# A graph convolution and an attention layer: two score chunks in turn with the products of two chunks

**Profile.** One profiled execution on the slowest core, in us unless ns is written; L12 is line 12 of the kernel. 1 busy time (PEld: TensorE's weight loads), 2 busy tenths in 40 slices (PEclk: granted clock), 3 DMA queues, 4 the chain that ended last, 5 costly groups with the idle time before them and its releaser, 6 DMA issues.

```text
span 1208.1 us, 22226 instructions
## 1 busy us (share of the span) xinstructions
PE 1172.8 (97%) x6266; PEld 999.5 (83%) x6266; DVE 810.7 (67%) x1384; ACT 496.5 (41%) x741; POOL 600.5 (50%) x1086
## 2 busy tenths in 40 slices
PE   7999999999999998999999999999999999999985
PEld 7888888888888876888888888888888888888864
DVE  6766556656655885767667767767767767767764
ACT  6533433433332762443443343343343343343341
POOL 0277777777778520343444444444444444443443
PEclk9999999999999999999999999999999999999997
DMA  8666676676664688799899899789898789888872
GB/s 263 217 218 222 231 226 216 222 234 213 223 231 150 174 236 213 199 215 208 189 210 213 192 216 206 200 219 205 201 214 217 194 213 211 200 211 210 205 168 50
DMA packets 153000, 249.33 MB, mean 206 GB/s; under 512 B 16560, under 2 KB 111536, under 8 KB 152976
## 3 DMA queue, kind: packets, MB, share of 16 engines
q1 hardware_dynamic: 148416, 236.58, 75.2%
q0 software_dynamic: 4560, 12.46, 3.2%
HBM read 160.89 MB, written 20.97 MB: 151 GB/s over the span
## 4 chain that ended last, share of the span: by engine, by line
PE 55%; DVE 1%; issue 1%; POOL 1%; DMA 0%; ACT 0%; SPq 0%; ACTq 0%; DVEq 0%; POOLq 0%
PE o_bank L581 18%; PE o_bank L583 9%; PE s_pair L410 9%; PE s_pair L412 9%; PE s_pair L411 9%; DVE pT_split L806 0%; DMA dealt<-scores 0%; POOL pT_split L1174 0%; PE t_bank L569 0%; ACT pT_split L753 0%; DVE pT L958 0%; DVE scores L936 0%; SPq L364 0%; POOL normed L1119 0%; DVE pT_last L958 0%
## 5 line engine op out<-in xcount | busy, mean ns | idle before, releaser
L581 PE MATMUL o_bank<-rhs_split,pT_split 128*128 128x512 f32 x1024 | 366.4, 396 | 10.7 <-DVE pT_split L806 6.4
L1174 POOL TENSOR_TENSOR pT_split<-pT,pT_split 128x512 fp32r<-128x512 f32 x126 | 163.2, 1295 | 375.9 <-ACT pT_split L753 375.1
L473 PE MATMUL o_bank<-rhs_split,a_split 128*128 128x512 f32 x1024 | 321.7, 395 | 0.0
L583 PE MATMUL o_bank<-rhs_split,pT_split 128*128 128x256 f32 x1024 | 288.4, 282 | 0.0
L753 ACT ACTIVATE pT_split<-pT 128x512 fp32r<-128x512 f32 x252 | 145.4, 624 | 328.0 <-DVE pT L958 323.7
L581 PEld LDWEIGHTS o_bank<-rhs_split,pT_split 128*128 128x128 f32 x1024 | 193.5, 189 | 58.8 <-POOL pT_split L1174 12.7
L476 PEld LDWEIGHTS o_bank<-rhs_split,a_split 128*128 128x128 f32 x1024 | 192.4, 188 | 45.5
L679 ACT ACTIVATE a_split<-a_raw 128x1024 fp32r<-128x1024 f32 x128 | 135.5, 1061 | 207.8 <-DMA a_raw<-in_adjT 161.9
L806 DVE TENSOR_TENSOR pT_split<-pT,pT_split 128x512 fp32r<-128x512 f32 x126 | 128.8, 1022 | 118.9 <-ACT pT_split L753 118.9
L410 PE MATMUL s_pair<-x1T_split,z_tile 128*128 128x512 f32 x512 | 206.8, 404 | 1.7 <-DVE row_max_of L936 1.0
L958 DVE STREAM_TRANSPOSE pT<-dealt 128x1024 f32<-128x1024 f32 x126 | 156.5, 1242 | 74.3 <-DMA dealt<-scores 69.4
(11 more groups left out here) (111 smaller groups left out, 1081.2 us busy)
## 6 DMA issues: line engine op xcount, KB each, us to landing
a_raw<-in_adjT SPq DMA_DIRECT2D x128, 512.0 KB, 6.0
adj_ring<-in_adj SPq DMA_DIRECT2D x128, 512.0 KB, 5.3
dealt<-scores SPq DMA_DIRECT2D x512, 128.0 KB, 4.1
z_scratch<-z_stage SPq DMA_DIRECT2D x32, 256.0 KB, 3.2
z_tile<-z_scratch SPq DMA_DIRECT2D x32, 256.0 KB, 4.1
x_raw<-in_xT SPq DMA_DIRECT2D x8, 512.0 KB, 4.3
resid<-in_x SPq DMA_DIRECT2D x32, 128.0 KB, 2.3
x_scratch<-normed POOLq DMA_DIRECT2D x32, 128.0 KB, 2.3
```

The lines of the kernel that those rows point to most:

```text
L473: pe.matmul(o_bank[slot][:, :], a_split[:, slot, c, HI, cols], rhs_split[:, jt, :, :], start=(jt == 0), stop=False)
L581: pe.matmul(o_bank[slot][:, :], pT_split[:, piece % 4, HI, k, :], rhs_split[:, jt, :, :], start=(jt == 0), stop=False)
L583: done = pe.matmul(o_bank[slot][:, D:2 * D], pT_split[:, piece % 4, LO, k, :], rhs_split[:, jt, HI, :], start=False, stop=(jt == TILES - 1))
L1174: pool.tensor_tensor(pT_split[:, PP * c % 4, LO], turned[:, 0:GT], pT_split[:, PP * c % 4, HI].bitcast(F32), ALU.subtract).then_inc(pT_lo_ ...
```

**Old kernel.**

| what | before |
|---|---|
| median of three runs | 1207.63 us |
| profiled execution, its span | 1209.78 us, 1208.1 us |
| TensorE busy in the span | 1172.8 us (97%) |
| VectorE, GpSimd, ScalarE busy | 810.7, 600.5, 496.5 us |
| attention, 700 to 1100 us: TensorE, VectorE, GpSimd, ScalarE busy | 400.0, 283.1, 169.3, 160.8 us |
| 450 to 490 us, where the attention starts: TensorE busy, granted clock | 34.8 of 40 us, 0.96 |
| 1160 to 1180 us: TensorE busy, granted clock | 14.5 of 20 us, 0.90 |
| 1180 to 1208 us: TensorE busy, granted clock | 14.8 of 28 us, 0.80 |
| waits of TensorE for pT_split, 440 to 560 us | 5.2 us in 2 waits, the longest 3.9 |
| waits of TensorE in 560 to 1180 us | 4.3 (GpSimd's pT_split, at 1177.5), 1.0 (an add), 0.5 |
| a hi and lo pair of products, start to start, after each long wait | 0.64 us for 5 and for 8 pairs, then 0.35 |
| mean of one: VectorE transpose, add, lo part; GpSimd lo part; ScalarE hi part, exp | 1.242, 1.215, 1.03; 1.295; 0.624, 1.141 us |

**Task.**

```python
def layer0(x, adj, W, b):
    return relu((adj @ x) @ W.T + b)

def layer1(x, spatial, edge, ...):
    q, k, v = x @ Wq.T + bq, x @ Wk.T + bk, x @ Wv.T + bv
    a = q @ k.T / sqrt(256) + spatial + edge
    return softmax(a, axis=-1) @ v

x = layernorm(x + layer0(x, adj, W, b))
x = layernorm(x + layer1(x, adj, adj, ...))
```

**Modification.** TensorE makes two score chunks and then the products of two chunks. Within the products all hi passes of the four pieces come first (each piece waits for its hi part alone), then all lo passes. The score matmuls read x1T_split in its stored order and write the bank permuted; adj is laid out for this by `bank_order` on the host. The add is done per bank, so two adds of half the size stand for each one, and the score waits for a bank and not for a pair. The row sums of a tile are moved behind all four score chunks of the next, in the last tiles behind the products of chunk 0. ScalarE, VectorE and GpSimd are reordered to match; GpSimd's Newton steps are parted from its row scaling and put ahead of its lo part of chunk 2. The first tile's adj chunks 2 and 3 have a place of their own and are loaded early, and the last two output tiles are stored by the SyncE queue.

```diff
     dealt = at("dealt", [P, DR, QUADS, AW], F32, R_WORK + 32 * KB)
+    adj_first = at("adj_first", [P, DR, SCW], F32, R_WORK + 32 * KB)
     pT = at("pT", [P, CT, P], F32, R_WORK + 40 * KB)
-    pT_last = [pT, at("pT_last", [P, CT, P], F32, R_WORK + 44 * KB)]
+    pT_last = [at("pT_last", [P, CT, P], F32, R_WORK + 44 * KB), pT]
...
             load_group(0, 0, False)
             load_group(0, 1, False)
+            load_adj(0, 0)
+            load_adj(0, 1)
             with sp.Fori(0, GROUPS // 2 - 1) as i:
                 for slot in range(2):
                     load_group(i + 1, slot, True)
                     store_z(i, slot)
...
             for slot in range(2):
                 sp.wait_ge(z_stored[slot], 16 * GT)
-            for slot in range(2):
                 sp.dma_start(z_tile[:, slot].bitcast(F32), z_dram[slot]).then_inc(z_loaded[slot], 16)
-            sp.wait_ge(x_added, TILES)
             for slot in range(2):
                 sp.wait_ge(x1b_stored[slot], 16 * TILES // 2)
+            for c in range(AR, SC):
+                sp.dma_start(adj_first[:, c - AR], adj[0][:, c * SCW:(c + 1) * SCW]).then_inc(adj_early[c - AR], 16)
+            sp.wait_ge(x_added, TILES)
             for slot in range(2):
                 sp.dma_start(resid[:, slot], x1b_dram[slot]).then_inc(x1b_loaded[slot], 16)
             store_z(GROUPS // 2 - 1, 0)
-            for c in range(AR, SC):
-                sp.wait_ge(s_ready, c - AR + 1)
-                load_adj(0, c)
-                if c == AR:
-                    store_z(GROUPS // 2 - 1, 1)
+            store_z(GROUPS // 2 - 1, 1)
             for c in range(AR):
-                sp.wait_ge(s_ready, SC + c - AR + 1)
+                sp.wait_ge(s_ready, 2 * (c + 1))
                 load_adj(1, c)
             for slot in range(2):
...
+            sp.wait_ge(ln_done, 2 * TILES - 1)
+            sp.dma_start(out[TILES - 2], normed[:, 0, :]).then_inc(last_stored, 16)
             sp.wait_ge(ln_done, 2 * TILES)
             sp.dma_start(out[TILES - 1], normed[:, 1, :]).then_inc(last_stored, 16)
-            sp.wait_ge(last_stored, 16)
+            sp.wait_ge(last_stored, 32)
...
-                need(pe, s_ready, SC * t + c - 1)
                 for b in range(2):
+                    need(pe, s_ready, SB * t + 2 * c + b - 3)
                     for h in range(HALVES):
-                        done = three_passes(s_bank[2 * (c % 2) + b],
+                        done = three_passes(s_bank[2 * (c % 2) + b].rearrange("p (a w j) -> p w a j", a=QUADS, j=S),
                                             lambda part: z_tile[:, slot, part, h, :],
-                                            lambda part: x1T_split[:, h, part, :].rearrange(
-                                                "p (c w a j) -> p c a w j", c=SC, w=WC, a=QUADS, j=S
-                                            )[:, c, b * QUADS // 2:(b + 1) * QUADS // 2, :, :],
+                                            lambda part: x1T_split[:, h, part, c * SCW + b * BANK:
+                                                                   c * SCW + (b + 1) * BANK]
+                                            .rearrange("p (w a j) -> p w a j", a=QUADS, j=S),
                                             h == 0, h == HALVES - 1)
-                done.then_inc(s_product, 1)
+                    done.then_inc(s_product, 1)
...
-            def attend(i, slot, c):
+            def attend(i, slot, c, chunks=1):
                 t = 2 * i + slot
                 if c == 0:
                     need(pe, o_read, t - 1)
-                chunk_ready(pe, t, c)
-                for piece in range(PP * c, PP * (c + 1)):
+                pieces = range(PP * c, PP * (c + chunks))
+                for piece in pieces:
+                    need(pe, pT_hi, HC * t + piece + 1)
                     for k in range(GT):
-                        jt = piece * GT + k
-                        pe.matmul(o_bank[slot][:, :], pT_split[:, piece % 4, HI, k, :], rhs_split[:, jt, :, :],
-                                  start=(jt == 0), stop=False)
+                        pe.matmul(o_bank[slot][:, :], pT_split[:, piece % 4, HI, k, :],
+                                  rhs_split[:, piece * GT + k, :, :], start=(piece == 0 and k == 0), stop=False)
+                for piece in pieces:
+                    need(pe, pT_lo_dve if piece % PP else pT_lo_pool, SC * t + piece // PP + 1)
+                    for k in range(GT):
                         done = pe.matmul(o_bank[slot][:, D:2 * D], pT_split[:, piece % 4, LO, k, :],
-                                         rhs_split[:, jt, HI, :], start=False, stop=(jt == TILES - 1))
+                                         rhs_split[:, piece * GT + k, HI, :], start=False,
+                                         stop=(piece == HC - 1 and k == GT - 1))
                     done.then_inc(pv_done, 1)
...
                 score(*ahead, 0)
-                attend(*behind, 2)
                 score(*ahead, 1)
-                attend(*behind, 3)
+                attend(*behind, 2, chunks=2)
+                score(*ahead, 2)
+                score(*ahead, 3)
                 move_sums(t, slot)
-                score(*ahead, 2)
-                attend(i, slot, 0)
-                score(*ahead, 3)
-                attend(i, slot, 1)
...
-                for c in range(SC):
+                for c in range(1, SC):
                     attend(i, 0, c)
+                attend(i, 1, 0)
                 move_sums(2 * i + 1, 1)
-                for c in range(SC):
+                for c in range(1, SC):
                     attend(i, 1, c)
...
                 exp(t, slot, 0)
-                for c in range(HC - PP, HC):
+                for c in range(2 * PP, 3 * PP):
                     pT_hi_part(t - 1, c)
-                for c in range(1, SC):
+                exp(t, slot, 1)
+                for c in range(3 * PP, HC):
+                    pT_hi_part(t - 1, c)
+                for c in range(2, SC):
                     exp(t, slot, c)
...
                 t = 2 * i + slot
-                dve.wait_ge(adj_loaded[c % AR], 16 * (SC // AR * t + c // AR + 1))
-                hold(dve, "vector", s_product, SC * t + c + 1)
-                dve.tensor_tensor_reduce(out=scores[:, slot, c * SCW:(c + 1) * SCW],
-                                         in0=s_pair[c % 2].rearrange("p b n -> p (b n)"),
-                                         in1=adj_ring[:, c % AR, :],
-                                         scale=1.0, scalar=-3.0e38, op0=ALU.add, op1=ALU.max,
-                                         accum_out=row_max_of[:, c:c + 1]).then_inc(s_ready, 1)
+                if isinstance(t, int) and t == 0:
+                    dve.wait_ge(adj_early[c - AR] if c >= AR else adj_loaded[c], 16)
+                    added = adj_first[:, c - AR, :] if c >= AR else adj_ring[:, c, :]
+                else:
+                    dve.wait_ge(adj_loaded[c % AR], 16 * (SC // AR * t + c // AR))
+                    added = adj_ring[:, c % AR, :]
+                for b in range(2):
+                    hold(dve, "vector", s_product, SB * t + 2 * c + b + 1)
+                    dve.tensor_tensor_reduce(out=scores[:, slot, c * SCW:(c + 1) * SCW]
+                                             .rearrange("p (a n) -> p a n", a=QUADS)[:, :, b * P:(b + 1) * P],
+                                             in0=s_bank[2 * (c % 2) + b].rearrange("p (a n) -> p a n", a=QUADS),
+                                             in1=added[:, b * BANK:(b + 1) * BANK]
+                                             .rearrange("p (a n) -> p a n", a=QUADS),
+                                             scale=1.0, scalar=-3.0e38, op0=ALU.add, op1=ALU.max,
+                                             accum_out=row_max_of[:, 2 * c + b:2 * c + b + 1]).then_inc(s_ready, 1)
...
-            def step(i, slot, before_last=False):
+            def step(i, slot):
                 t = 2 * i + slot
                 behind, ahead = (i - 1 + slot, 1 - slot), (i + slot, 1 - slot)
+                pT_lo(t - 1, 2)
+                transpose_p(t - 1, 3)
+                add_adj(*ahead, 0)
                 pT_lo(t - 1, 3)
-                add_adj(*ahead, 0)
+                add_adj(*ahead, 1)
                 transpose_p(t, 0)
                 pT_lo(t, 0)
-                add_adj(*ahead, 1)
                 transpose_p(t, 1)
-                if before_last:
-                    add_adj(*ahead, 2)
                 residual(*behind)
                 residual_stats(*behind)
                 pT_lo(t, 1)
-                if not before_last:
-                    add_adj(*ahead, 2)
-                transpose_p(t, 2)
-                if not before_last:
-                    pT_lo(t, 2)
+                add_adj(*ahead, 2)
                 add_adj(*ahead, 3)
                 whole_max(t + 1, 1 - slot)
-                if before_last:
-                    pT_lo(t, 2)
```

(132 more changed lines are left out.)

7 lines of the change are left out of this document (1 added, 6 removed).

**After the run.** The edit saved 2.2% of the run time.

The changed kernel took 1180.87 us (median of five runs, 1180.75 to 1181.16), against 1207.63 us for the kernel before: a ratio of 0.9777, 95% interval 0.9763 to 0.9792. It gained 26.8 us where 12 were forecast, and lies under the forecast range of 1189 to 1206 us.

The account below looks back on a forecast made before the run. The prediction took TensorE, never idle in 400 us of the attention loop, to set the time: 1207.6 us less 4 us of matmul pace and 8 us of waits and half clock at the ends made 1196 us, range 1189 to 1206.

Parts of the forecast that it names:

- The pace term: TensorE's matmuls in the attention loop: likeliest 4 us less; 3.6 us slower if the permuted write costs what the read did.
- The unbroken read gives 0.005 us a score matmul, 7 to 8 us.: Attention loop: with a free permuted write, 1536 score matmuls give back 0.005 us each, 7 to 8 us.
- The permuted write into PSUM may cost what the permuted read did.: Score matmuls' write into PSUM: if it costs what the permuted read did, the loop is 3.6 us slower.
- Grouping the products by shape, all hi passes and then all lo passes, costs 3.6 us.: Products in the loop: grouping gives nothing and may cost 0.0035 us a pair, 3.6 us over 1024 pairs.
- Only TensorE's pace and its waits at the ends can change the end.: Whole kernel: TensorE, never idle in 400 us of the attention loop, sets the time; only these two count.
- The forecast of no new waits in the loop: Double products: refilling pieces needs about 5 us, the lo pass is wanted 5.7 + 3.7 us later; no wait expected.
- 8 us from the two ends, a bit over half of 15.5 us of waits and half clock.: Head and tail: early adj chunks, moved Newton steps and alternating transpose buffers remove 8 us of TensorE's 15.5 us.
- GpSimd's Newton steps of the row normalisation: Tail: taking them out from ahead of GpSimd's last lo was one of three changes together worth 8 us.
- Eight adds for four make VectorE late, 1225 us.: Loop, strongest way to slower: VectorE hands over the second double product late, 1 us a tile over 29 tiles; 1225 us.

**Why the prediction was wrong.**

**The step that failed.** The prediction added up 4 us from a faster pace of TensorE in the loop and 8 us from shorter waits at its two ends, 12 us in all; the medians show 26.8 us. Both terms were too small, the pace most. In the profiled executions, 28.8 us apart, the loop gave 14.3 us and the ends 8.8 and 5.7 us. The pace term was made of 7 to 8 us for the score matmuls, less 3.6 us for grouping the products by shape. The first measures 12 us, and the second had the wrong sign.

**The main cause.** The score matmuls read x1T in strips of 32 numbers before and in its stored order, unbroken, after. That took their distance from 0.236 to 0.228 us and a step of the loop (one tile) from 22.72 to 22.26 us. With the strip read put back into the changed kernel the time was 1195.97 us (15.1 us more, a step of 22.73 us). But the gain needs the new order of the other engines. With the unbroken read alone in the kernel before the time was 1214.06 us, slower than without, and with the read and the hi passes ahead of the lo passes 1210.54 us, at steps of 22.9 us.

The reason is a second limit close to the first: a cycle through VectorE, made of the row maximum of the next tile, the exponential, the DMAs that deal the result over the partitions, the transpose of its first chunk, and lo parts and adds up to the next maximum. In the kernel before, TensorE was never idle from 700 to 1100 us, while VectorE waited 39.5 us for the dealt scores, once a step. VectorE never waited for TensorE there, and ScalarE did only twice, 4.2 us in all. The new order puts other work of VectorE between the maximum and that transpose, and VectorE's wait is gone; ScalarE now waits 57.9 us for TensorE, once a step. The order is shown by a pair with one TensorE program, reading unbroken and taking one chunk at a time: 1183.26 us with the new order of VectorE and ScalarE, 1210.45 us with the old, where neither of them waits for TensorE.

| kernel | time us | step us | VectorE's waits for dealt scores, 700 to 1100 us |
|---|---|---|---|
| before | 1207.63 | 22.72 | 39.5 |
| before, unbroken read | 1214.06 | 22.95 | 37.7 |
| before, unbroken read, GpSimd's new order | 1217.25 | 23.08 | 24.8 |
| before, unbroken read, grouped by shape | 1210.54 | 22.94 | 35.3 |
| after, one chunk, old VectorE and ScalarE order | 1210.45 | 23.2 | 26.3 |
| after, one chunk at a time | 1183.26 | 22.30 | none |
| after, hi and lo passes in turn | 1187.98 | 22.48 | none |
| after, strip read | 1195.97 | 22.73 | none |
| after | 1180.87 | 22.26 | none |

Point by point:

- **"The unbroken read gives 0.005 us a score matmul, 7 to 8 us."** Right in kind, short in size: they went from 0.236 to 0.228 us, since within a run of one shape they get down to 0.2267 us; that is 0.008 x 1536 = 12 us. Taking the read out cost 15.1 us. The price had been taken from projections in runs of twelve, at 0.231 us, where the first few are slower.
- **"The permuted write into PSUM may cost what the permuted read did."** It costs nothing: 0.2267 us for score matmuls that write in pieces of 32 numbers, 0.227 us for the hi passes, which write unbroken. The Trainium skill, PSUM — Partial Sum Buffer, Specifications (TRN2), says that any non-contiguous access pattern there slows matmuls significantly. The trace disagrees for pieces of this size.
- **"Grouping the products by shape, all hi passes and then all lo passes, costs 3.6 us."** A pair is a 512-column matmul with the hi part of the probabilities and a 256-column one with their lo part. The step is wrong in sign. A grouped pair takes 0.346 us, a little less than the 0.3475 us in turn beside the strip read. Beside the unbroken read the same pair in turn takes 0.351 us and more. With the passes in turn put back the changed kernel took 1187.98 us, 7.1 us more.
- **"Only TensorE's pace and its waits at the ends can change the end."** This held for the kernel that was built, but the reason given for it was too weak. That TensorE is never idle in 400 us doesn't show how close the next limit is, and it was close enough that the read alone made nothing faster. The forecast of no new waits in the loop came true only with the new order of VectorE and ScalarE, which the sum had at nothing. That the omission did no harm was luck: it hid a need and not a gain.
- **"8 us from the two ends, a bit over half of 15.5 us of waits and half clock."** More went. In the changed kernel TensorE waits 3.2 us at the end of the loop and not at all at the start of the attention, and its granted clock stays at 1.00 in both places, so 12.3 of the 15.5 us are gone. At the start the new orders and the early adj loads each do most of it: TensorE began the scores of the third tile at 487.29 us in the kernel before and at 478.52 us in the changed one, at 481.90 us with the adj loads alone put back to their old times (3.2 us more in all), and at 478.90 us with early loads, one chunk at a time and the old order of VectorE and ScalarE. GpSimd's Newton steps of the row normalisation, named as a cause at the end, are worth 0.9 us: with GpSimd's old order in its last full turn TensorE waited 3.42 us for it and ran on at a granted clock of 0.63, but lost four smaller waits for ScalarE. The old order of VectorE and ScalarE costs 2.4 us behind the last score matmul (42.3 against 39.9 us in the one-chunk pair). The rest of the ends is not parted.
- **"Eight adds for four make VectorE late, 1225 us."** Not in the new order, though two half adds take 1.22 us a chunk from start to start and the whole one took 1.15 us. (1225 us also takes the 4 us of pace as kept; with the ends' 8 us alone it would be 1229 us.) In the old order the half adds lengthen VectorE's cycle by about 4 x 0.07 = 0.28 us a step, an estimate from these starts, so part or all of the 0.23 us by which the read alone lengthened the step is theirs. No run has the half adds in the old order without the read. How far below 22.72 us the cycle of the kernel before lay was not measured either; that only 4.2 us in 400 were spent waiting for TensorE says that it was near.

**What to carry to other kernels.**

A busy engine at 100% names the first limit only: before its work is made cheaper, look for waits that come once a step on the other engines and follow them round until they close a cycle, since that cycle's length is the next limit. Here it was VectorE's 2.2 us wait for a DMA that its own maximum had released. Look also whether anyone waits for the busy engine: where hardly anyone does, a second limit may be near, as it was here. Changes that each lower one of two near limits can measure as nothing or as a loss alone and as 2% together, so undo them one by one from the finished kernel too, and not only add them one by one.

**What the runs showed of the hardware that was not expected.**

- A 512-column matmul whose right operand comes in strips of 32 numbers (128 bytes) starts 0.2358 to 0.2367 us after the one before, in runs of 12 and of 24; with an unbroken one it falls to 0.2267 us after about five. The Trainium skill, TensorE: Matmul & The Clock Gate, Back-to-back issue gap, puts the gap of isolated matmuls at N / 2.4 + 2.5 ns. By it an estimate is 215.8 ns at 512 columns and 109.2 ns at 256; this kernel's best are 226.7 and 119 ns, so the formula runs below the trace. Why the first few of a shape are slower, and why a pair in turn takes 0.3475 us in one kernel and 0.351 to 0.355 us in another, is open.
- VectorE's lo part takes 0.69 us when GpSimd is still and 1.37 us when GpSimd's own lo part runs. In the kernel before, as the timeline of each engine has it:

```profile
803.67 1.30 POOL L1174 TENSOR_TENSOR pT_split<-pT,pT_split 128x512 fp32r<-128x512 f32 x1 [3.89 <-ACT pT_split L753]
```

```profile
804.15 1.37 DVE L806 TENSOR_TENSOR pT_split<-pT,pT_split 128x512 fp32r<-128x512 f32 x1 [1.30 <-ACT pT_split L753]
```

GpSimd's ends at 804.97, and VectorE's, 0.55 us later, at 805.52. By the Trainium skill, SBUF — State Buffer, SBUF: two separate sides, the port pair that the two share is an exclusive lock when VectorE has two SBUF inputs and GpSimd reads SBUF, so the later one stands until the other is done. This trace agrees but for 0.14 us: VectorE ends 0.55 us behind GpSimd, and alone it takes 0.69 us. In the changed kernel VectorE's lo part has a mean of 1.27 us against 1.03, and TensorE never waits for it in the loop.
